# The causal mask of the third pass: added by VectorE in PSUM instead of by four identity matmuls a slot

## What was changed

The four matmuls that add the mask through the identity are dropped, and the scores matmuls close their own accumulation. A new function on VectorE waits for both heads' scores, adds the mask in place to the four diagonal blocks of `psc` (128 x 512 f32, the bf16 mask broadcast over them), and then signals what the row maxima wait for.

```diff
@@ pe_scores
         if i == 0:
             self.prev.pe_psum_read(e)
-            e.wait_ge(self.s_tab[2], 16)
...
             e.matmul(self.psc[:, hi * 512:hi * 512 + 128], q[:, o:o + 128],
-                     k[:, o:o + 128], start=True, stop=False,
+                     k[:, o:o + 128], start=True, stop=True,
                      tile_position=(64 * hi, 0))
...
             e.matmul(self.psc[:, hi * 512 + 128:hi * 512 + 384],
                      q[:, o + 128:o + 256], k[:, o:o + 256],
-                     start=False, stop=False, tile_position=(64 * hi, 0))
-        for hi in range(2):
-            for c0 in (0, 256):
-                ins = e.matmul(
-                    self.psc[:, hi * 512 + c0:hi * 512 + c0 + 128], self.ident,
-                    self.cmask, start=False, stop=(c0 == 256))
-        ins.then_inc(self.s_smm, 1)
+                     start=True, stop=True, tile_position=(64 * hi, 0)
+                     ).then_inc(self.s_sraw, 1)
@@ VectorE
+    def dve_mask(self, e, i):
+        e.wait_ge(self.s_sraw, 2 * i + 2)
+        if i == 0:
+            e.wait_ge(self.s_tab[2], 16)
+        blocks = self.psc.rearrange("p (h b c) -> p h b c", h=2, b=2)[
+            :, :, :, 0:128]
+        e.tensor_tensor(
+            blocks, blocks,
+            self.cmask.unsqueeze(1).unsqueeze(1).to_broadcast([128, 2, 2, 128]),
+            ALU.add).then_inc(self.s_smm, 1)
@@ dve, in every slot
                 i = 16 * s + j
+                self.dve_mask(e, i)
                 self.dve_max(e, i)
```

More of the change, by code:

```diff
@@ L1241, in __init__ @@
         self.s_rot = n("rotated")
-        self.s_smm, self.s_max, self.s_exp = n("scores"), n("max"), n("exp")
+        self.s_sraw, self.s_smm = n("scores_raw"), n("scores_masked")
+        self.s_max, self.s_exp = n("max"), n("exp")
         self.s_pt, self.s_pte = n("probT"), n("probT_evicted")
```

## The program it belongs to

```python
qkv = (x @ Wqkv.T).reshape(B, L, 3, H, HD).transpose(2, 0, 3, 1, 4)
q, k = _rope(q), _rope(k)
att = jnp.einsum('bhnqd,bhnkd->bhnqk', qb, kb) * scale
causal = jnp.tril(jnp.ones((BS, BS), dtype=bool))
att = jnp.where(causal, att, jnp.finfo(att.dtype).min)
att = jax.nn.softmax(att, axis=-1)
out = jnp.einsum('bhnqk,bhnkd->bhnqd', att, vb)
return out @ Wout.T
```

## Baseline

| | before |
|---|---|
| time, median of 3 runs | 2683.01 us (2682.26 to 2809.66) |
| profiled execution's own time | 2683.09 us |
| its span, slowest core (5) | 2681.6 us (cores 2668.7 to 2681.6) |
| busy over the span: TensorE, VectorE, ScalarE | 95%, 49%, 42% |
| busy in 1200 to 1300 us, inside the third pass: TensorE, VectorE, ScalarE | 100.00, 72.88, 76.68 us of 100 |
| busy in 1593 to 1680 us, about its last stripe: TensorE, VectorE, ScalarE | 78.08, 51.85, 48.99 us of 87 |
| TensorE waiting for the exponentials before the scores, 1047 to 1680 us | 12.5 us, 12 times, the longest 7.4 |
| VectorE waiting for the masked scores, same stretch | 148.5 us, 112 times |
| VectorE waiting for the swapped rows, same stretch | 18.5 us, 7 times |

### Its profile

One profiled execution on the slowest core, in us unless ns is written; L12 is line 12 of the kernel. 1 busy time (PEld: TensorE's weight loads), 2 busy tenths in 40 slices (PEclk: granted clock), 3 DMA queues, 4 the chain that ended last, 5 costly groups with the idle time before them and its releaser, 6 DMA issues.

```text
span 2681.6 us, 47859 instructions; the slowest of 8 cores (2668.7 to 2681.6 us)
## 1 busy us (share of the span) xinstructions
PE 2553.5 (95%) x16352; PEld 1266.5 (47%) x16352; DVE 1307.0 (49%) x2245; ACT 1138.2 (42%) x1855; POOL 615.5 (23%) x1017
## 2 busy tenths in 40 slices
PE   6999999988999898999999999999999999999998
PEld 3555555543444443555555555444444444444443
DVE  2555555565666543677767776432323232323222
ACT  3444444444554553777777775212121211112110
POOL 2222222223555541123222331310101010000000
PEclk9999999998999998999999999999999999999999
DMA  9445555544464534454455434710101120111101
GB/s 191 103 111 134 123 130 134 131 106 129 146 164 144 158 126 119 111 131 120 117 131 142 129 106 153 255 68 32 71 25 71 40 74 29 71 48 48 48 16 48
DMA packets 99290, 283.80 MB, mean 106 GB/s; under 512 B 9904, under 2 KB 40848, under 8 KB 98864
## 3 DMA queue, kind: packets, MB, share of 16 engines
q0 software_dynamic: 55040, 129.51, 20.2%
q1 hardware_dynamic: 44016, 151.23, 18.3%
HBM read 239.29 MB, written 85.98 MB: 121 GB/s over the span
## 4 chain that ended last, share of the span: by engine, by line
PE 78%; DMA 5%; issue 4%; DVE 4%; POOL 4%; DVEq 3%; ACT 2%; SPq 0%; ACTq 0%; POOLq 0%
PE p_pg L2042 23%; PE p_pd L2080 12%; PE p_pj L499 7%; PE p_pj L1469 6%; PE p_pj L520 4%; PE p_pj L601 4%; PE p_pj L1480 4%; PE p_pj L1493 3%; PE p_pj L226 2%; DMA p_wv<-l0a_wvT 2%; PE p_pj L980 2%; POOL c_xt L328 2%; DMA c_xl<-xmid 1%; PE p_pj L953 1%; PE p_psc L1523 1%
## 5 line engine op out<-in xcount | busy, mean ns | idle before, releaser
L2042 PE MATMUL p_pg<-p_xnT,p_wg 128*128 128x512 bf16 x1440 | 341.5, 380 | 5.8 <-ACT p_sl L2002 4.5
L2042 PE MATMUL p_pg<-p_xnT,p_wu 128*128 128x512 bf16 x1440 | 340.2, 379 | 0.0
L2080 PE MATMUL p_pd<-p_wd,p_hact 128*128 128x512 bf16 x1536 | 336.2, 379 | 0.0
L2019 DVE TENSOR_TENSOR p_hact<-p_pg,p_sl 128x512 bf16<-128x512 f32 x180 | 124.4, 691 | 426.8 <-PE p_pg L2042 413.9
L2002 ACT ACTIVATE p_sl<-p_pg 128x512 f32<-128x512 f32 x180 | 107.3, 597 | 491.2 <-PE p_pg L2042 491.2
L189 POOL TENSOR_SCALAR c_ve<-c_mvo 128x1 f32<-128x1 f32 x128 | 54.8, 428 | 1059.8 <-DVE c_mvo L271 1059.0
L178 DVE BATCH_NORM_STATS2 c_sti<-c_xl 128x6 f32<-128x512 f32 x252 | 161.2, 681 | 198.9 <-DMA c_xl<-x_in 102.3
L1469 PE MATMUL p_pj<-p_xnT,p_wqkv 128*128 128x512 bf16 x1024 | 233.9, 383 | 4.6 <-DVE p_out L1153 4.6
L2080 PEld LDWEIGHTS p_pd<-p_wd,p_hact 128*128 128x128 bf16 x1536 | 149.1, 98 | 174.6
L2042 PEld LDWEIGHTS p_pg<-p_xnT,p_wg 128*128 128x128 bf16 x1440 | 141.1, 98 | 177.1 <-issue 8.4
L2042 PEld LDWEIGHTS p_pg<-p_xnT,p_wu 128*128 128x128 bf16 x1440 | 140.9, 98 | 170.0 <-issue 0.2
(11 more groups left out here) (128 smaller groups left out, 4117.0 us busy)
## 6 DMA issues: line engine op xcount, KB each, us to landing
xmid<-c_xt POOLq DMA_DIRECT2D x96, 512.0 KB, 3.5
c_xl<-xmid SPq DMA_DIRECT2D x96, 512.0 KB, 4.9
c_xt<-xmid SPq DMA_DIRECT2D x96, 512.0 KB, 4.0
c_xt<-x_in SPq DMA_DIRECT2D x34, 512.0 KB, 4.5
p_swp<-p_raw SPq DMA_DIRECT2D x128, 128.0 KB, 3.6
y<-c_xt POOLq DMA_DIRECT2D x32, 512.0 KB, 3.0
c_xl<-x_in SPq DMA_DIRECT2D x30, 512.0 KB, 6.3
wg<-l1f_wgT POOLq DMA_DIRECT2D x4, 1536.0 KB, 22.9
```

Source lines behind the costliest of these rows:

```text
L2019: e.tensor_tensor(self.hact[hc], self.pg[(2 * hc + 1) % 4], self.silu[hc % 2], ALU.mult).then_inc(self.s_ha, 1)
L2042: ins = e.matmul(bank, w[hc // 6][:, o:o + 128], self.xnT[:, c * 512:(c + 1) * 512], start=(c == 0), stop=(c == NCH - 1))
L2080: ins = e.matmul(self.pd[g % 3], self.hact[hc][:, t * 128:t * 128 + 128], self.wd[hc // 6][:, (hc % 6) * D + eh * 512: (hc % 6) * D + eh * ...
```

## On the chip

The kernel now needs 0.82% more time.

The first comparison gave a ratio of 1.0082 to the kernel before (95% interval 1.005 to 1.0114), with a profiled execution of 2702.93 us. The same kernel measured again, in twelve further runs, gave 0.9984 (0.9951 to 1.0017), median 2686.72 us. Ratios leave out the executions in a second, slower state, in which the cores of a die show a lower granted clock; the medians over all runs, where given, do not. The first interval lies above one and the second holds it, so the two ratios alone do not settle the sign.

What follows compares the result with a forecast made beforehand. TensorE was taken to bound the third pass's steady stripes, busy 100 of 100 us against VectorE's 72.9. Terms: -29.4 + 13 + 1.5 = about -15 us, giving 2668 us, range 2655 to 2688; within 2%: 0.95.

Steps and rivals of the forecast that it cites:

- 0.23 us leave every slot: TensorE's stream: dropping four identity matmuls saves 0.23 us in each of 128 slots, 29.4 us in all.
- All 29.4 us lie on the path: Third pass: TensorE bounds there, so the whole 29.4 us of removed matmuls shortens the kernel.
- The mask costs 0.75 us: VectorE: the added mask operation, 0.69 us, with its own signal before the maxima takes 0.75 us a slot, 96 us in all.
- 1.8 us a stripe are given back at the late slots: Where VectorE comes late after waiting for swapped rows, masks delay the scores: 1.8 us a stripe, 13 us in seven stripes.
- The rest of VectorE's slots absorb the mask: In most slots the mask fits VectorE's wait for scores (148.5 us in all); its share rises from 73% to about 88%.
- 1.5 us in the last stripe: Last stripe, slots without dense work: scores, maxima and exponentials follow each other; three slots at about 0.5 us cost 1.5 us.
- The rival that was named: VectorE over 100% in RoPE and statistics slots; TensorE waits 4 to 5 us a stripe, not 1.8; about 2690 us; no chance given.

## Looking back

### Why the prediction was wrong

It forecast 2668 us, 15 us faster: 29.4 us saved by dropping the matmuls, 13 given back where VectorE comes late after the DMA, 1.5 in the last stripe. The first comparison gave a ratio of 1.0082, with 2702.93 us in the profiled run; the repeat gave 0.9984 (0.9951 to 1.0017) and a median of 2686.72 us. Summed over the slots of eight cores the change costs 4.9 us. The repeat's time lies inside the stated 2655 to 2688 us by the width of that range alone: the gain that it was built on was not there.

**Main cause of the measured outcome.** Once in each of the six middle stripes VectorE waits for a DMA of swapped rows, and SyncE issues that DMA behind a reload that waits for a store. RoPE's second half started 24.03 us after the stripe's first scores before and 24.23 us after, though slot 5's scores now come at 22.6 instead of 23.75 us. The gain of the five slots ahead was lost there, the mask behind the wait came on top, and in most stripes TensorE's clock fell after the longer pause. The two slots there took 17.2 us more in six stripes, against 16.6 us gained in the 98 other slots from stripe 0's third to the end of stripe 6. With that DMA issued about 8 us earlier and nothing else, the changed kernel took 2665.02 us (ratio 0.9932) and these slots were 0.1 us shorter than those of the old kernel with the same early DMA.

**"0.23 us leave every slot."** Right as a size: ordinary slots went from 4.57 to 4.35 and from 5.02 to 4.80 us. **"All 29.4 us lie on the path" is the step that failed.** With the matmuls dropped and no mask at all, the kernel gained some 21 us (ratio 0.9917), not 29.4. Work taken out ahead of an arrival that does not move up with it, 5 x 0.22 = 1.1 us a stripe, in good part lengthens the wait: the two slots behind the wait grew by 3.2 us in six stripes instead of shrinking by 2.8, and the last stripe gave 2.1 us instead of 3.5. The arrival is not wholly fixed. With the matmuls out alone it came 0.6 us earlier in the stripe; the mask then pushed it 0.8 us later again, since the store ahead of the swap waits for GpSimd, and GpSimd for VectorE's statistics. The bound was read off a stretch in which TensorE was busy for 100 of 100 us, but matmul busy time runs over short waits, and the wait for the DMA, though seen, was costed only as a place where the mask hurts.

**"The mask costs 0.75 us."** 0.69 for the operation was right; the maxima then wait for its signal, 0.86 us from start to start.

**"1.8 us a stripe are given back at the late slots."** That VectorE comes late there was right, the size too small. Slot 5 grew by 2.0 us (5.58 to 7.58) and slot 6 by 0.87 (4.83 to 5.70), and neither made its own saving of 0.22: 3.3 us a stripe, 19.9 in six stripes, where 13 in seven were forecast. Of the 3.3 us about 1.3 are the arrival, which now comes 1.6 us after slot 5's scores instead of 0.3; 0.9 are the one mask in line behind it; and 0.7 are the clock. TensorE's idle time in slot 5 went from 0.5 to 2.5 us on average, and in 33 of the 48 cases (six stripes, eight cores) its clock was then at the 1.2 GHz level for part of slot 6, which took 6.03 us instead of 4.98: about 4 us a core. In one case, a pause of 3.41 us, the granted clock was 0.72 over the next 5.9 us, and 16 matmuls took 4.72 us instead of 3.62. The length of the pause alone does not decide: on core 2 of the kernel before, pauses of 2.54 and 0.57 us in that place left the clock at 1.00, and in the changed kernel cases with 2.6 us of idle time went without the fall and others with 1.7 us had it. The Trainium skill, page "TensorE: Matmul & The Clock Gate", section "Loop structure matters more than you think", says that a long DMA wait between every matmul makes TensorE go cold; the trace agrees in the 33 cases, with VectorE between the DMA and TensorE, and not in the other 15.

**"The rest of VectorE's slots absorb the mask."** Nearly. The forecast load was right: VectorE was busy for 87.6 us of the 100 from 1200 (core 5, repeated run), and 88% were forecast. With the mask added and the matmuls kept, 84 ordinary slots grew by only 0.7 us. With both parts of the change they gained 14.6 us of the 18.9 that the removal alone gives: in the shorter slots the mask is no longer free, in slots 8, 10 and 13 above all, 4.3 us in all.

**"1.5 us in the last stripe."** It took 77.0 us against 73.7, and 71.6 with neither mask: the mask costs 5.4 us there. In its slots without dense work scores, mask, maxima and exponentials follow each other, and the removal gave 2.1 us instead of 3.5.

**The rival that was named** put the loss in the RoPE and statistics slots, where VectorE would be loaded over 100%, and the time at 2690 us. The time is near the repeat's 2686.72, but most of the loss has another cause: it went away with the early DMA, which leaves VectorE's work as it was. A smaller part of the rival is true. With the early DMA TensorE still waited for the exponentials at the end of slots 6 and 8, 0.9 us a stripe and 5.4 us in six, and this, with the mask's price in the last stripe, is most of what kept the mask on VectorE 11 to 12 us faster than the identity matmuls and not 29.

**The measure.** The 2702.93 us of the first profile are a core that ran at a clock of 0.81 from before its first mask; it ended 20 us behind core 5 of the same run. Five of the old kernel's twelve comparable runs show two or four cores with a mean clock as low, and took 2698.3 to 2706.1 us.

### What to carry to other kernels

Before counting a saving in every iteration, find what in the loop arrives by a longer chain than the one you shorten (a DMA behind a store, here): what is saved ahead of it is in good part waited away. Then look at who stands in line behind that arrival, since work moved to that engine is paid in full there and a longer pause can cost TensorE's clock as well. Look also at whether the moved work sits in the chain that the arrival hangs on. Here the cheaper step was to issue that DMA earlier: the order of two lines on SyncE gave 5 us to the old kernel and some 22 to the new one.

### What the runs showed of the hardware

- A VectorE operation in place on 128x512 f32 in PSUM with a broadcast bf16 operand took 0.69 us, the time of one of that shape that reads PSUM and writes SBUF (0.691 us), and showed no contention with TensorE: with it added to the kernel that keeps the identity matmuls, 84 ordinary slots grew by 0.7 us in all.
- A wait of VectorE on its own previous instruction's signal cost 0.17 us from that instruction's end, 22.0 us over 124 slots.
- After idle times of TensorE of 1.5 to 3.9 us in one slot, the clock fell to the 1.2 GHz level in 33 of 48 cases; after 2.54 and 0.57 us in the same slot of the kernel before it stayed at 1.00.
- A DMA instruction held back by a semaphore holds back those behind it on its issuing engine: the swap's issue moved from 17.9 to 9.4 us of the stripe by being put ahead of the reload. The Trainium skill, page "DMA: Bandwidth & Descriptors", section "Anatomy of one DMA — SWDGE (gpsimd) path", has it that a semaphore wait happens on the issuing sequencer before dispatch; the trace agrees for SyncE, whose two reloads took 11.26 us to issue.
- In the first profiled run of the changed kernel cores 2 and 3 ran at a granted clock of 0.81 and 0.80 from 1060 to 1160 us, at the third pass's start, and cores 0 and 1 of the same die at 0.97 and 0.98. The Trainium skill, page "TensorE: Matmul & The Clock Gate", Part 1, describes a peak-current limit of 13/16 that takes the whole die; the share fits, but here two of a die's four cores were in it.
